# A five-slot ring for raw weights, a ring of its own for down parts, and low parts made three units ahead

## The chip, the cores and the metric

The kernel runs on the eight cores of one Trainium2 chip. Each core works on its own 512 tokens and holds no part of another's work. The metric is the device time in microseconds (us) of the slowest core.

A core has five engines that run their own lists of instructions in order and wait for one another through semaphores: TensorE (PE: matmuls), VectorE (DVE), ScalarE (ACT), GpSimd (POOL), and SyncE (SP), which here only issues DMA transfers.

## The reference

For 16 x 256 tokens of 128 features the reference adds three things, all from the layer-normed input `xn`:

```
xn  = layernorm(x)
out = x + lru(xn) + routed_experts(xn) + shared_expert(xn)
lru(xn):     Bu = B_norm xn;  h_t = lambda * h_(t-1) + Bu_t  (complex, 128 states);  Re(C h) + D xn
routed(xn):  sum over 64 experts of rw[t, e] * (silu(xn Wg_e) * (xn Wu_e)) Wd_e     (88 hidden each)
             rw: sigmoid scores, 4 of 8 groups, 8 of 64 experts, normalised, times 2.5
shared(xn):  (silu(xn Sg) * (xn Su)) Sd                                             (176 hidden)
```

All inputs and outputs are float32.

## The kernel before, in words

The experts are computed densely. Their hidden columns are cut into 46 **units** of 128 (two of 88 for the shared expert), and the units from 2 on lie in 11 **groups** of four: group i holds the units 2+4i to 5+4i. The raw weights of a group (gate, up and down, 128x512 each, called **blocks** 3i, 3i+1 and 3i+2) come in one transfer of 768 KB into `raw_w`, a ring of four groups.

For unit u PE computes **gate(u)** and **up(u)** (lines 930 to 938): three passes each into a PSUM bank, since a float32 product is formed as high weight x high input + low weight x high input + high weight x low input, with parts of type float32r. The parts are made beforehand: ACT casts a raw block to its high part (`block_hi`, line 550), POOL subtracts that from the raw block for the low part (`block_lo`, line 443). Both go by the table `SLOT_OF` (line 271), which names for each block the unit behind which it is made; `w_parts` is a ring of four groups.

Then ACT applies silu to the gate bank, DVE multiplies the up bank by the routing weights (`up`, line 714) and then by the silu (`product`, line 730). **down(u)** (line 940) adds the unit's share to `p_y`, four or five units behind the gates (`DOWN_TRAIL`). For a group in `FULL_GROUPS` it is one float32 matmul of raw weights. For any other group it is split: ACT casts the product to `hid_hi` (`hi(u)`, line 584, two or three units behind its silu), and the rest `hid_lo` is formed on POOL (`lo(u)`, line 477) or, for even units from 16 on, on DVE (`unit_lo`, line 827, behind the next unit's product), where the product then lies in the gate's PSUM bank and blocks that bank until `unit_lo` has read it. Three passes follow, as for gate and up.

From unit 16 on a gate uses one of four banks by u % 4 (line 182), so gate(22) needs what gate(18) used, and gate(31) what gate(27) used.

The recurrence runs beside this, one step behind one unit: POOL's `clamp` of angles behind its unit 15, ACT's `sine` (behind ACT's unit 18), `cosine` and `drive_tables`, POOL's four rotations `re_cos`, `im_sin`, `im_cos`, `re_sin` (behind its units 18, 20, 22 and 23, line 535), DVE's sums `in_re` and `in_im` (behind its up(24) and up(26), line 862), four scans on DVE (units 27 to 29), four more rotations and two more sums, `h_re` and `h_im`. `in_im` waits for `re_sin`. POOL's loop (line 538) takes for each u: `lo(u)`, the blocks of slot u, the step of the recurrence.

SP issues the load of group i as soon as its slot in the ring is free (lines 380 to 390): the gate and up low parts of group i-4 made, and its downs done if it is full, or its down low part made if it is split.

Of the kernel before, what the change touches and what calls it, by code (L numbers as in the profile page):

```python
# [18 lines left out]
F32R = mybir.dt.float32r  # L19
# [5 lines left out]
P = 128  # L25
# [30 lines left out]
def build(nc, x_tok, x_feat, small, shared_down, lru_mats, routed, out):  # L56
# [3 lines left out]
    PG = E // NG  # L60
    R = P // E
    GROUPS, _, KINDS, GU, _ = routed.shape
    SH = shared_down.shape[0]
    SC = shared_down.shape[1]
# [3 lines left out]
    W = GU * P  # L68
# [8 lines left out]

    HI_TRAIL = ((16, 3), (U, 2))
    DOWN_TRAIL = ((7, 7), (10, 6), (11, 5), (15, 4), (40, 5), (U, 4))
    FULL_GROUPS = (0, 1, 4, 6, 8, GROUPS - 1)  # L80
    W_RING = 4
    RAW_RING = 4
    HALF_T = T // 2
    assert D == P and R * E == P and SUB * E <= 512

# [1 line left out]
    with ctx:  # L87
        def sb(name, shape, dt=F32):
            return ctx.enter_context(nc.sbuf_tensor(name, shape, dt))
# [4 lines left out]
        def sem(name):  # L94
            return ctx.enter_context(nc.semaphore(name))
# [33 lines left out]
        raw_lru = sb("raw_lru", [P, 4, P])  # L129
        lru_w = [sb(f"lru_w_{h}", [P, 4, P], F32R) for h in ("hi", "lo")]  # L130
        raw_w = sb("raw_w", [P, RAW_RING, KINDS, W])
        w_parts = [sb(f"w_{h}", [P, W_RING, KINDS, W], F32R) for h in ("hi", "lo")]

        up_w = sb("up_w", [P, UP_RING, T])
        hid = sb("hid", [P, RING, T])
# [22 lines left out]
        def part(k):  # L158
# [63 lines left out]
        g_ready, u_ready, silu_ready, up_ready, hid_ready, hi_ready, lo_ready, y_done = (  # L222
            sem(s) for s in ("g_ready", "u_ready", "silu_ready", "up_ready", "hid_ready", "hi_ready", "lo_ready",
                             "y_done"))
# [13 lines left out]
        def block_part(b, h):  # L238

            i, kind = divmod(b, KINDS)  # L240
            return w_parts[h][:, i % W_RING, kind, :]

        def raw_block(b):
            i, kind = divmod(b, KINDS)
            return raw_w[:, i % RAW_RING, kind, :]

        def unit_weights(u, kind):

            if u >= SC:
                i, c = divmod(u - SC, GU)  # L250
                return [w[:, i % W_RING, kind, c * P:(c + 1) * P] for w in w_parts]
            return [w[:, kind, u * SH:(u + 1) * SH] for w in shared]

        def full_down(u):
# [3 lines left out]
            i, c = divmod(u - SC, GU)  # L258
            return raw_w[:, i % RAW_RING, 2, c * P:(c + 1) * P]

        def last_unit(i):
            return SC + GU * (i + 1) - 1
# [4 lines left out]

        FULL = [u for u in range(U) if u < SC or (u - SC) // GU in FULL_GROUPS]
        SPLIT = [u for u in range(U) if u not in FULL]
        HEAD_BLOCKS = [0, 1, 3, 4, 6, 7]  # L270
        SLOT_OF = {9: 7, 10: 8, 8: 9, 11: 10, 12: 12, 13: 13, 14: 15} | {
            b: (b // KINDS - 1) * GU + b % KINDS + (b // KINDS == GROUPS - 2)
            for b in range(5 * KINDS, BLOCKS) if b % KINDS < 2 or b // KINDS not in FULL_GROUPS}
        LATER_BLOCKS = sorted(SLOT_OF, key=SLOT_OF.get)
        BLOCK_ORDER = HEAD_BLOCKS + LATER_BLOCKS
# [4 lines left out]
        def slot_blocks(u):  # L280
            return [b for b in LATER_BLOCKS if SLOT_OF[b] == u]

        def wait_block_hi(eng, b):
            eng.wait_ge(w_hi_ready, BLOCK_ORDER.index(b) + 1)

        def wait_block_lo(eng, b):
            eng.wait_ge(w_lo_ready, BLOCK_ORDER.index(b) + 1)
# [57 lines left out]
        def wait_part_free(eng, b):  # L345

            i, kind = divmod(b, KINDS)
            if i >= W_RING:
                eng.wait_ge(u_ready if kind < 2 else y_done, last_unit(i - W_RING) + 1)

        def hid_place(u):

# [16 lines left out]
        def _(sp):  # L369
# [10 lines left out]
            for i in range(2, GROUPS):  # L380
                if i >= RAW_RING:

                    for kind in range(2):
                        wait_block_lo(sp, (i - RAW_RING) * KINDS + kind)
                    if i - RAW_RING in FULL_GROUPS:
                        sp.wait_ge(y_done, last_unit(i - RAW_RING) + 1)
# [12 lines left out]
        def _(pool):  # L399
# [43 lines left out]
            def block_lo(b):  # L443
                wait_block_hi(pool, b)
                wait_part_free(pool, b)
                pool.tensor_tensor(block_part(b, 1), raw_block(b), block_part(b, 0).bitcast(F32),  # L446
                                   ALU.subtract).then_inc(w_lo_ready, 1)
# [29 lines left out]
            def lo(u):  # L477
                wait_hi(pool, u)
                pool.tensor_tensor(hid_parts[1][:, u % RING, :], hid[:, u % RING, :],  # L479
                                   hid_parts[0][:, u % RING, :].bitcast(F32), ALU.subtract).then_inc(lo_ready, 1)  # L480
# [57 lines left out]
            for u in range(EARLY, U - GU):  # L538
                if u in POOL_LO:
                    lo(u)  # L540
                for b in slot_blocks(u):
                    block_lo(b)
                if u in between:
                    between[u]()

        @block.scalar
        def _(act):
            act.preload_act_table(ACT.Sigmoid)

            def block_hi(b):  # L550
                act.wait_ge((first_loaded, first_loaded, first_down_loaded)[b] if b < KINDS else raw_loaded[b // KINDS],
                            16)
                wait_part_free(act, b)
                act.copy(block_part(b, 0), raw_block(b)).then_inc(w_hi_ready, 1)  # L554
# [334 lines left out]
        def _(pe):  # L889
# [40 lines left out]
            def gate_and_up(u):  # L930
                for kind, (bank, ready) in enumerate(((GATE_BANK[u], g_ready), (UP_BANK[u], u_ready))):
                    if u >= SC and (u - SC) % GU == 0:
                        wait_block_lo(pe, (u - SC) // GU * KINDS + kind)
                    wait_bank_free(pe, u, bank)
                    three_passes(banks[bank][0:rows(u), :], unit_weights(u, kind), x_parts, True, True).then_inc(
                        ready, 1)
                    if u == RING + 1 and kind == 0:
                        weight_turn()

            def down(u):  # L940
                first, last = u == 0, u == U - 3
                if u in FULL:
                    if u == 0:
                        pe.wait_ge(sdown_loaded, 16)
                    if u == SC:
                        pe.wait_ge(first_down_loaded, 16)
                    if u >= SC + GU and (u - SC) % GU == 0:
                        pe.wait_ge(raw_loaded[(u - SC) // GU], 16)
                    wait_hid(pe, u)
                    pe.matmul(p_y[:, :], full_down(u), hid_place(u), start=first, stop=last).then_inc(y_done, 1)  # L950
                    return
                if (u - SC) % GU == 0:
                    wait_block_lo(pe, (u - SC) // GU * KINDS + 2)
                wait_lo(pe, u)
                moving = [h[:, u % RING, :] for h in hid_parts]
                three_passes(p_y[:, :], unit_weights(u, 2), moving, first, last).then_inc(y_done, 1)
# [40 lines left out]
            def first_gate_and_up():  # L997

                pe.wait_ge(shared_hi_ready, 1)
                for h in range(2):  # L1000
                    pe.wait_ge(x_hi_ready, h + 1)
                    for kind in range(2):
                        pe.matmul(first_banks[kind][:, half(h)], unit_weights(0, kind)[0], x_hi[:, half(h)],
                                  start=False, stop=False)
                pe.wait_ge(small_loaded, 16)
                for h in range(2):
                    logits(h)
                pe.wait_ge(shared_lo_ready, 1)
                for kind in range(2):
                    pe.matmul(first_banks[kind], unit_weights(0, kind)[1], x_hi[:, :], start=False, stop=False)  # L1010
                pe.wait_ge(x_lo_ready, 2)
                for kind in range(2):
                    pe.matmul(first_banks[kind], unit_weights(0, kind)[0], x_lo[:, :], start=False, stop=True).then_inc(
                        (g_ready, u_ready)[kind], 1)
# [68 lines left out]
```

## Time and profile before

| | us |
|---|---|
| median of 3 runs | 119.65 (119.54 to 120.45) |
| the profiled execution, its own time | 119.88 |
| its span on the slowest core (core 2) | 118.1 |
| busy: PE, DVE, POOL, ACT | 112.4, 86.9, 81.3, 63.6 |

The page counts an engine's busy time and its share of the span. The timeline lists instructions with start, duration, engine, line, operation, what is written and read, and in brackets the idle time just before it with what ended it. PE's matmuls overlap: a pass of 512 columns is listed with some 0.39 us, but the next one starts 0.23 us after it, so PE's pace is read from starts. The span runs from the first instruction to the last; the execution's own time is 1.8 us more.

### The profile page before, as it was taken

The numbers are of one execution on the slowest core, as the hardware profiler recorded it, in microseconds if no ns is written. First come the engines' busy times: TensorE is split into PE (matmuls) and PEld (weight loads), VectorE is DVE, ScalarE is ACT, GpSimd is POOL, SyncE is SP. The second block draws the span as 40 slices with busy tenths as digits, with TensorE's granted clock in tenths as the row PEclk, the third lists the DMA queues.
The fourth block names the chain that finished last, engine by engine and source line by source line (L and its number), as shares of the span: only waits on it lengthen the run. The fifth ranks groups of instructions, "written<-read, shape, count | busy, mean of one in ns | idle before, by whom it ended". The sixth has DMA issues, their size and how long they took to land.

```text
span 118.1 us, 1499 instructions; the slowest of 8 cores (116.7 to 118.1 us)
## 1 busy us (share of the span) xinstructions
PE 112.4 (95%) x444; PEld 79.3 (67%) x444; DVE 86.9 (74%) x170; ACT 63.6 (54%) x120; POOL 81.3 (69%) x81
## 2 busy tenths in 40 slices
PE   6999999999999999599999999999999899999990
PEld 2357688566577678388777587876688575788770
DVE  0676994899624679665776899999899579898522
ACT  4038998474153989609837741726763613752100
POOL 4256999999700789997999879870849996553000
PEclk9999999999999999999999999999999999999999
DMA  2999980000250089700000019400034000000002
GB/s 86 124 311 287 330 308 4 0 0 6 29 237 0 0 283 233 289 0 6 0 0 0 0 31 329 176 0 0 6 96 171 0 0 0 0 0 0 0 0 89
DMA packets 2842, 10.12 MB, mean 86 GB/s; under 512 B 315, under 2 KB 1043, under 8 KB 2835
## 3 DMA queue, kind: packets, MB, share of 16 engines
q1 hardware_dynamic: 2835, 10.04, 27.5%
q8 instruction: 3, 0.05, 0.2%
q14 instruction: 4, 0.03, 0.1%
HBM read 9.78 MB, written 0.26 MB: 85 GB/s over the span
## 4 chain that ended last, share of the span: by engine, by line
PE 78%; POOL 11%; issue 4%; DMA 3%; DVE 1%; ACT 1%; SPq 0%; POOLq 0%; DVEq 0%
PE p_y L950 17%; PE p_u L914 8%; PE p_u L916 8%; PE p_u L915 7%; PE p_g L916 6%; PE p_g L915 6%; PE p_g L914 6%; POOL w_lo L446 5%; POOL hid_lo L479 4%; PE p_y L914 3%; PE p_y L916 3%; DMA x_in<-x_tok 3%; PE p_y L915 3%; PE p_s L914 2%; PE p_s L916 2%
## 5 line engine op out<-in xcount | busy, mean ns | idle before, releaser
L446 POOL TENSOR_TENSOR w_lo<-raw_w,w_hi 128x512 fp32r<-128x512 f32 x28 | 37.3, 1349 | 1.7 <-ACT w_hi L554 1.7
L720 DVE TENSOR_TENSOR up_w<-p_u,weight_T 128x512 f32<-128x512 f32 x41 | 28.0, 684 | 14.2 <-PE p_u L916 12.2
L577 ACT ACTIVATE p_g<-p_g 128x512 f32<-128x512 f32 x34 | 19.9, 585 | 22.6 <-PE p_g L916 22.6
L479 POOL TENSOR_TENSOR hid_lo<-hid,hid_hi 128x512 fp32r<-128x512 f32 x13 | 17.1, 1318 | 18.4 <-ACT hid_hi L588 18.4
L950 PE MATMUL p_y<-hid,raw_w 128*128 128x512 f32 x44 | 22.1, 592 | 0.0
L554 ACT CAST w_hi<-raw_w 128x512 fp32r<-128x512 f32 x28 | 17.4, 620 | 5.7 <-DMA raw_w<-routed 5.7
L914 PE MATMUL p_g<-x_hi,w_hi 128*128 128x512 f32 x37 | 20.3, 548 | 0.0
L914 PE MATMUL p_u<-x_hi,w_hi 128*128 128x512 f32 x44 | 17.9, 407 | 1.7 <-POOL w_lo L446 1.7
L735 DVE TENSOR_TENSOR hid<-p_g,up_w 128x512 f32<-128x512 f32 x26 | 17.9, 688 | 1.3 <-DVE up_w L720 0.5
L916 PE MATMUL p_u<-x_lo,w_hi 128*128 128x512 f32 x44 | 17.4, 396 | 0.0
L915 PE MATMUL p_u<-x_hi,w_lo 128*128 128x512 f32 x44 | 17.3, 394 | 0.0
L916 PE MATMUL p_g<-x_lo,w_hi 128*128 128x512 f32 x37 | 14.6, 394 | 0.0
L915 PE MATMUL p_g<-x_hi,w_lo 128*128 128x512 f32 x37 | 14.5, 392 | 0.0
L914 PEld LDWEIGHTS p_u<-x_hi,w_hi 128*128 128x128 f32 x44 | 8.3, 188 | 5.0 <-POOL w_lo L446 3.4
L914 PEld LDWEIGHTS p_g<-x_hi,w_hi 128*128 128x128 f32 x37 | 7.0, 188 | 4.9 <-issue 2.4
L950 PEld LDWEIGHTS p_y<-hid,raw_w 128*128 128x128 f32 x44 | 8.2, 188 | 2.7 <-issue 1.0
L915 PEld LDWEIGHTS p_g<-x_hi,w_lo 128*128 128x128 f32 x37 | 7.0, 189 | 4.3 <-issue 3.4
L916 PEld LDWEIGHTS p_u<-x_lo,w_hi 128*128 128x128 f32 x44 | 8.2, 187 | 2.0
L915 PEld LDWEIGHTS p_u<-x_hi,w_lo 128*128 128x128 f32 x44 | 8.3, 188 | 1.7
L916 PEld LDWEIGHTS p_g<-x_lo,w_hi 128*128 128x128 f32 x37 | 6.9, 187 | 1.6
L914 PE MATMUL p_y<-hid_hi,w_hi 128*128 128x512 f32 x20 | 8.0, 400 | 0.0
L916 PE MATMUL p_y<-hid_lo,w_hi 128*128 128x512 f32 x20 | 7.9, 393 | 0.0
(168 smaller groups left out, 178.6 us busy)
## 6 DMA issues: line engine op xcount, KB each, us to landing
raw_w<-routed SPq DMA_DIRECT2D x10, 768.0 KB, 8.1
raw_w<-routed SPq DMA_DIRECT2D x1, 512.0 KB, 7.1
x_in<-x_tok SPq DMA_DIRECT2D x2, 128.0 KB, 3.2
raw_w<-routed SPq DMA_DIRECT2D x1, 256.0 KB, 8.7
raw_lru<-lru_mats SPq DMA_DIRECT2D x1, 256.0 KB, 8.8
x_res<-x_feat SPq DMA_DIRECT2D x1, 256.0 KB, 12.9
y_feat<-early_up SPq DMA_DIRECT2D x2, 128.0 KB, 1.8
small_in<-small SPq DMA_DIRECT2D x1, 242.0 KB, 5.4
```

Source lines behind the costliest of these rows:

```text
L446: pool.tensor_tensor(block_part(b, 1), raw_block(b), block_part(b, 0).bitcast(F32), ALU.subtract).then_inc(w_lo_ready, 1)
L479: pool.tensor_tensor(hid_parts[1][:, u % RING, :], hid[:, u % RING, :], hid_parts[0][:, u % RING, :].bitcast(F32), ALU.subtract).then_inc( ...
L554: act.copy(block_part(b, 0), raw_block(b)).then_inc(w_hi_ready, 1)
L577: act.activation(early_silus[u][0:rows(u), :] if u < EARLY else gate, gate, ACT.Silu).then_inc(silu_ready, 1)
L720: dve.tensor_tensor(up_w[:, u % UP_RING, :], banks[UP_BANK[u]][:, :], weight_T[:, :], ALU.mult).then_inc(up_ready, 1)
L735: dve.tensor_tensor(hid_place(u), banks[GATE_BANK[u]][:, :], up_w[:, u % UP_RING, :], ALU.mult).then_inc(hid_ready, 1)
L914: pe.matmul(out_, w_hi, m_hi, start=start, stop=False)
L915: pe.matmul(out_, w_lo, m_hi, start=False, stop=False)
L916: return pe.matmul(out_, w_hi, m_lo, start=False, stop=stop)
L950: pe.matmul(p_y[:, :], full_down(u), hid_place(u), start=first, stop=last).then_inc(y_done, 1)
```

## The change

There are four edits.

- `RAW_RING` goes from 4 to 5, so the load of group i waits for group i-5; the load of group 4 waits for nothing.
- The down parts of split groups leave `w_parts` (which keeps gate and up) and get the rings `down_hi` and `down_lo` of three groups. A down part of the fourth split group on waits for the last down of the split group three before it.
- Group 4 leaves `FULL_GROUPS`. Its units 18 to 21 become split: units 18 and 20 get their low part on DVE, 19 and 21 on POOL. Its down block 14 was cast and subtracted before too, though nothing read it.
- POOL makes the blocks of slot u+3 behind `lo(u)` instead of those of slot u, from u = 10 on; at u = 9 it makes the slots 9 to 12. In `SLOT_OF` the blocks 12, 13 and 14 (group 4) move to slots 11, 12 and 13; ACT goes by the slot itself, as before.

```diff
-    FULL_GROUPS = (0, 1, 4, 6, 8, GROUPS - 1)
+    FULL_GROUPS = (0, 1, 6, 8, GROUPS - 1)
+    SPLIT_GROUPS = [i for i in range(GROUPS) if i not in FULL_GROUPS]
+    DOWN_RING = 3
+    POOL_AHEAD = 3
     W_RING = 4
-    RAW_RING = 4
+    RAW_RING = 5
...
-        w_parts = [sb(f"w_{h}", [P, W_RING, KINDS, W], F32R) for h in ("hi", "lo")]
+        w_parts = [sb(f"w_{h}", [P, W_RING, 2, W], F32R) for h in ("hi", "lo")]
+        down_parts = [sb(f"down_{h}", [P, DOWN_RING, W], F32R) for h in ("hi", "lo")]
...
             i, kind = divmod(b, KINDS)
+            if kind == 2:
+                return down_parts[h][:, SPLIT_GROUPS.index(i) % DOWN_RING, :]
             return w_parts[h][:, i % W_RING, kind, :]
...
-                return [w[:, i % W_RING, kind, c * P:(c + 1) * P] for w in w_parts]
+                return [block_part(i * KINDS + kind, h)[:, c * P:(c + 1) * P] for h in range(2)]
...
-        SLOT_OF = {9: 7, 10: 8, 8: 9, 11: 10, 12: 12, 13: 13, 14: 15} | {
+        SLOT_OF = {9: 7, 10: 8, 8: 9, 11: 10, 12: 11, 13: 12, 14: 13} | {
...
-            if i >= W_RING:
-                eng.wait_ge(u_ready if kind < 2 else y_done, last_unit(i - W_RING) + 1)
+            if kind < 2 and i >= W_RING:
+                eng.wait_ge(u_ready, last_unit(i - W_RING) + 1)
+            if kind == 2 and SPLIT_GROUPS.index(i) >= DOWN_RING:
+                eng.wait_ge(y_done, last_unit(SPLIT_GROUPS[SPLIT_GROUPS.index(i) - DOWN_RING]) + 1)
...
                 if u in POOL_LO:
                     lo(u)
-                for b in slot_blocks(u):
-                    block_lo(b)
+                if u < 2 * GU + 1:
+                    slots = [u]
+                elif u == 2 * GU + 1:
+                    slots = range(u, u + POOL_AHEAD + 1)
+                else:
+                    slots = [u + POOL_AHEAD]
+                for slot in slots:
+                    for b in slot_blocks(slot):
+                        block_lo(b)
                 if u in between:
                     between[u]()
```

POOL's list from the clamp (`angles`) to `re_sin` (the second `lru<-lru,gnsin_t`), first before. `w_lo` is a low part of a weight block, `hid_lo` is `lo(u)`, here of units 17 and 23, and the rows on `lru` are the rotations:

```order
L485 TENSOR_SCALAR angles<-angles 128x256
L446 TENSOR_TENSOR w_lo<-raw_w,w_hi 128x512
L479 TENSOR_TENSOR hid_lo<-hid,hid_hi 128x512
L446 TENSOR_TENSOR w_lo<-raw_w,w_hi 128x512 x2
L493 TENSOR_TENSOR lru<-lru,gcos_t 128x512
L446 TENSOR_TENSOR w_lo<-raw_w,w_hi 128x512
L493 TENSOR_TENSOR lru<-lru,gnsin_t 128x512
L446 TENSOR_TENSOR w_lo<-raw_w,w_hi 128x512
L493 TENSOR_TENSOR lru<-lru,gcos_t 128x512
L479 TENSOR_TENSOR hid_lo<-hid,hid_hi 128x512
L493 TENSOR_TENSOR lru<-lru,gnsin_t 128x512
```

The same piece now, with `down_lo` for the low part of a down block:

```order
L493 TENSOR_SCALAR angles<-angles 128x256
L487 TENSOR_TENSOR hid_lo<-hid,hid_hi 128x512
L454 TENSOR_TENSOR w_lo<-raw_w,w_hi 128x512 x2
L501 TENSOR_TENSOR lru<-lru,gcos_t 128x512
L487 TENSOR_TENSOR hid_lo<-hid,hid_hi 128x512
L501 TENSOR_TENSOR lru<-lru,gnsin_t 128x512
L487 TENSOR_TENSOR hid_lo<-hid,hid_hi 128x512
L454 TENSOR_TENSOR w_lo<-raw_w,w_hi 128x512 x2
L501 TENSOR_TENSOR lru<-lru,gcos_t 128x512
L487 TENSOR_TENSOR hid_lo<-hid,hid_hi 128x512
L454 TENSOR_TENSOR down_lo<-raw_w,down_hi 128x512
L501 TENSOR_TENSOR lru<-lru,gnsin_t 128x512
```

Behind the clamp, `re_sin` was the 11th instruction of POOL and is now the 13th: the `hid_lo` of units 19 and 21 are new, and the blocks made here are 18, 19, 21, 22, 23 instead of 15 to 19. Ahead of the clamp the number of instructions from `lo(10)` on stays at ten.

ACT's list from the sine on, first before, where `p_g1`, `p_g2`, `p_g0` and `p_s` are the gate banks of units 20, 21, 22 and of 19 and 23 (silu), and `hid_hi` is `hi(u)`, here of unit 17:

```order
L593 ACTIVATE nsin_t<-angles 128x256
L594 ACTIVATE angles<-angles 128x256
L577 ACTIVATE p_s<-p_s 128x512
L588 CAST hid_hi<-hid 128x512
L600 ACTIVATE cos_t<-angles,cols 128x256
L577 ACTIVATE p_g1<-p_g1 128x512
L554 CAST w_hi<-raw_w 128x512
L607 ACTIVATE gnsin_t<-nsin_t,cols 128x256
L608 ACTIVATE gcos_t<-cos_t,cols 128x256
L577 ACTIVATE p_g2<-p_g2 128x512
L554 CAST w_hi<-raw_w 128x512
```

And now, with `hid_hi` of the units 17, 18 and 19:

```order
L608 ACTIVATE nsin_t<-angles 128x256
L609 ACTIVATE angles<-angles 128x256
L592 ACTIVATE p_s<-p_s 128x512
L603 CAST hid_hi<-hid 128x512
L615 ACTIVATE cos_t<-angles,cols 128x256
L592 ACTIVATE p_g1<-p_g1 128x512
L603 CAST hid_hi<-p_g0 128x512
L569 CAST w_hi<-raw_w 128x512
L622 ACTIVATE gnsin_t<-nsin_t,cols 128x256
L623 ACTIVATE gcos_t<-cos_t,cols 128x256
L592 ACTIVATE p_g2<-p_g2 128x512
L603 CAST hid_hi<-hid 128x512
```

The casts of units 18 and 19 have come in, and the casts of the blocks 18 and 19 (`w_hi`) stand one and two places further back.

## Rows read from the trace of the kernel before

**Rows 1.** The page, part 1: busy time, share of the span, instructions.

```profile
PE 112.4 (95%) x444; PEld 79.3 (67%) x444; DVE 86.9 (74%) x170; ACT 63.6 (54%) x120; POOL 81.3 (69%) x81
```

**Rows 2.** The waits, whole span: who waited for whom, total, times, longest.

```profile
ACT w_hi L554 <- DMA raw_w<-routed: 5.7, 3, 2.7
...
PE p_u L914 <- POOL w_lo L446: 1.7, 2, 1.2
```

**Rows 3.** The waits of SP's DMA queue, same columns.

```profile
SPq L386 <- PE p_y L950: 74.6, 4, 26.2
```

**Rows 4.** Timeline of PE: the two stalls, and starts that give the pace.

```profile
47.28 0.40 PE L916 MATMUL p_g<-x_lo,w_hi 128*128 128x512 f32 x1
48.86 0.50 PE L914 MATMUL p_u<-x_hi,w_hi 128*128 128x512 f32 x1 [1.18 <-POOL w_lo L446]
...
50.35 0.40 PE L914 MATMUL p_s<-x_hi,w_hi 128*128 128x512 f32 x1
...
52.44 0.39 PE L914 MATMUL p_g<-x_hi,w_hi 128*128 128x512 f32 x1
...
56.61 0.39 PE L914 MATMUL p_g<-x_hi,w_hi 128*128 128x512 f32 x1
...
76.25 0.39 PE L914 MATMUL p_s<-x_hi,w_hi 128*128 128x512 f32 x1
...
91.96 0.40 PE L916 MATMUL p_g<-x_lo,w_hi 128*128 128x512 f32 x1
92.86 0.50 PE L914 MATMUL p_u<-x_hi,w_hi 128*128 128x512 f32 x1 [0.51 <-POOL w_lo L446]
```

**Rows 5.** The chain of waits: a full down of unit 18, start, length.

```profile
60.47 0.86 PE p_y L950 x2
```

**Rows 6.** Timeline of POOL: from the first split unit to `re_sin`.

```profile
38.96 1.30 POOL L479 TENSOR_TENSOR hid_lo<-hid,hid_hi 128x512 fp32r<-128x512 f32 x1 [6.98 <-ACT hid_hi L588]
...
52.53 0.40 POOL L485 TENSOR_SCALAR angles<-angles 128x256 f32<-128x256 f32 x1
...
54.80 1.30 POOL L479 TENSOR_TENSOR hid_lo<-hid,hid_hi 128x512 fp32r<-128x512 f32 x1 [0.60 <-ACT hid_hi L588]
...
65.48 1.30 POOL L479 TENSOR_TENSOR hid_lo<-hid,hid_hi 128x512 fp32r<-128x512 f32 x1 [0.65 <-ACT hid_hi L588]
66.73 1.28 POOL L493 TENSOR_TENSOR lru<-lru,gnsin_t 128x512 f32<-128x512 f32 x1
```

**Rows 7.** Timeline of ACT: the sine, the casts of blocks 18 and 19.

```profile
52.97 0.42 ACT L593 ACTIVATE nsin_t<-angles 128x256 f32<-128x256 f32 x1 [3.65 <-POOL angles L485]
...
55.55 0.60 ACT L554 CAST w_hi<-raw_w 128x512 fp32r<-128x512 f32 x1
...
57.38 0.60 ACT L554 CAST w_hi<-raw_w 128x512 fp32r<-128x512 f32 x1
```

**Rows 8.** Timeline of DVE: product(19), `in_re`, `in_im`, scans, product(27).

```profile
54.26 0.69 DVE L735 TENSOR_TENSOR hid<-p_s,up_w 128x512 f32<-128x512 f32 x1 [1.53 <-ACT p_s L577]
...
64.38 1.00 DVE L846 TENSOR_TENSOR lru<-lru 128x512 f32<-128x512 f32 x1
...
68.87 0.95 DVE L846 TENSOR_TENSOR lru<-lru 128x512 f32<-128x512 f32 x1
...
70.94 2.53 DVE L854 TENSOR_TENSOR_SCAN lru<-decay,lru 128x256 f32<-128x256 f32 x2
73.39 0.66 DVE L735 TENSOR_TENSOR hid<-p_s,up_w 128x512 f32<-128x512 f32 x1
...
74.57 0.68 DVE L854 TENSOR_TENSOR_SCAN lru<-decay,lru 128x256 f32<-128x256 f32 x1
```

**Rows 9.** Timeline of DVE: the sum `h_re`.

```profile
87.54 1.62 DVE L846 TENSOR_TENSOR lru<-lru 128x512 f32<-128x512 f32 x1
```

**Rows 10.** Timeline of POOL: the two instructions beside `h_re`.

```profile
87.31 1.29 POOL L479 TENSOR_TENSOR hid_lo<-hid,hid_hi 128x512 fp32r<-128x512 f32 x1 [1.96 <-ACT hid_hi L588]
88.56 1.75 POOL L446 TENSOR_TENSOR w_lo<-raw_w,w_hi 128x512 fp32r<-128x512 f32 x1
```

## The prediction, made blind

> **What bounds the kernel now.** First the page's busy times: PE works 112.4 of 118.1 us [rows 1], so no engine but PE can be the bound over the whole span, and what can be gained is what PE loses. Then the waits: the only engine that PE itself is seen waiting for, once started, is POOL's low part of weights, twice, 1.7 us [rows 2]. The timeline of PE shows both places. Units 19 and 20 start 2.09 us apart, nine passes of 0.232 us. Ahead of up(18) the start comes 1.58 us after the pass before it, so 1.35 are lost, and from there to gate(19) it takes 1.49 for six passes (1.39), so a restart costs another 0.10. Ahead of up(38) it is 0.90, so 0.67 lost, and 0.10 again [rows 4]. Both times the missing thing is the low part of an up block (13 and 28) that stands in POOL's list behind low parts of hidden units that themselves wait for ACT. The reader should also see how tight the recurrence is: DVE starts `in_im` at 68.87 [rows 8], and `re_sin`, which it waits for, ended at 66.73 + 1.28 = 68.01 [rows 6]. That is a reserve of 0.86 us on an engine that PE does not wait for now.
>
> **The fifth raw slot.** SP stands 74.6 us for downs of full groups [rows 3]; most of that goes. ACT waits 5.7 us for such loads [rows 2]. PE's two stalls name POOL, not a load, so I cost this at nothing; its cover is that ACT idles in those places anyway. If a load came late it would cost at most ACT's longest such wait, 2.7 us.
>
> **POOL three units ahead, blocks 12 and 13.** POOL idles 6.98 us ahead of `lo(10)` [rows 6]. The low parts of blocks 11, 12 and 13 now fall into that time, as soon as ACT has cast them. The stall ahead of up(18) goes: -1.45. Blocks 27 and 28 come ahead of `lo(33)`, and the stall ahead of up(38) goes: -0.77.
>
> **Group 4 split.** A full down takes PE 0.86 us [rows 5], a split one three passes, 0.70. Four of them: -0.64. Against that stand four casts on ACT, two low parts on DVE and two on POOL, in the stretch from 52 to 68 us, where POOL idles only 0.60 and 0.65 us [rows 6]. The parts of block 14 were made before as well, so they add nothing. If all this were hidden, the sum would be -2.86 us.
>
> **What is late next, first: gate(22).** ACT's `sine` waits for POOL's clamp; before it did so for 3.65 us [rows 7]. From `lo(10)` at 38.96 to the clamp at 52.53 POOL has ten instructions before and ten after, and `lo(10)` still waits for ACT. So the clamp does not come earlier, and ACT's list behind the sine does not either. Unit 18 is now split with its product in bank p_g0, so gate(22), which needs that bank, waits for DVE's `lo(18)`, and that for the cast `hi(18)`. This cast takes the place of the cast of block 18: 55.55, to 56.15 [rows 7]. `lo(18)` costs DVE some 0.69 (as its product(19) [rows 8]; two operands of the same size), so it ends near 56.9. Gate(22) started at 56.61 before and could start at 55.16 now [rows 4]; it starts near 56.95. **The whole gain of the first stall is spent there**, with 0.45 more including a restart. Behind the four cheaper downs PE is 0.2 ahead of before.
>
> **What is late next, second: `re_sin`.** Behind the clamp it was POOL's 11th instruction and is now the 13th. Before, the 11 ran from 52.93 to 68.01 with 1.25 idle, 1.26 each [rows 6]. Two more: +2.5. The idle time grows too. `lo(17)` still waits for ACT until 54.80, but block 15 no longer stands ahead of it: 1.87 idle for 0.60. The low part of block 18 waits for a cast that now ends near 56.65 (one cast later, about 0.5): 0.6. That of block 19 waits for one that starts at 57.38 + 2 x 0.5 and ends near 59.0: 1.05. Together 3.5 for 1.25, +2.25. So `re_sin` ends 4.8 us later, near 72.8. A low part made three units ahead waits for ACT's cast in ACT's unit u+3, and what stands behind it in POOL's list waits along.
>
> **Who waits for that.** DVE runs in order: behind `in_im` stand product(26), up(27), two scans and product(27). `in_im` starts 4.8 - 0.86 = 3.95 us later, and product(27), which ended at 73.39 + 0.66 = 74.05 [rows 8], ends near 78.0. Gate(31) uses the bank of gate(27) and needs this product. It started at 76.25 [rows 4], so PE stands 1.8 us later there than before. That is without collisions between DVE and POOL, which the rows do show. `h_re` took 1.62 us and ended at 89.16 [rows 9], 0.6 after POOL's next instruction started at 88.56, and that took 1.75 rather than 1.26 [rows 10]: DVE stood until POOL's running instruction was through, then POOL stood for DVE. With POOL busy throughout, `in_re` costs it 0.5. `in_im` is released by the end of `re_sin`, just when POOL goes on to `lo(25)`, so it stands for 1.25 and works 0.6, 1.85 in place of 0.95 [rows 8]. This adds 0.5 + 0.9: gate(31) 3.2 later. The two scans took 2.53 beside a busy POOL, and one beside an idle one 0.68 [rows 8]; they may come down to 1.4, since POOL soon has nothing to do but wait for them. So gate(31) is between 0.6 (no collisions, quick scans) and 3.2 late. I take collisions, which the `h_re` row is nearest to, and half of the scans' saving: 2.6.
>
> The Trainium skill (SBUF — State Buffer, Who interferes with whom) states that a DVE instruction with two SBUF inputs and a POOL instruction that reads SBUF exclude each other for the whole of the one that started first. The row of `h_re` agrees with it (1.62 and 1.75). By the rule alone gate(31) would be 3.2 late and the time 122.3; by the 0.95 that `in_im` took before, 1.8 late and 120.9.
>
> **The sum.** Gate(31) +2.6, the second stall -0.77, two restarts +0.2: +2.0 us on the profiled execution's 119.88, so 121.9. That execution lies 0.23 above the median of the runs shown, 119.65; the changed kernel's median should stand as much lower: **121.7 us**. The rest of the span (four last rotations, the two sums, the join) moves along: the join stands behind all downs but two, so it needs the last state parts only near the end. This case's own range is 119.6 (gate(31) only 0.6 late) to 122.3.
>
> The two new waits of the down ring cost nothing: the cast of block 17 on ACT now waits for down(13), which PE ends near 49.1, while ACT would stand for the clamp until 52.97 in any case.
>
> **The rivals.**
>
> - *All of it is hidden.* POOL has 6.98 us of idle time to give and PE waits for nothing but POOL, which speaks for it. Against it speak the ten instructions ahead of the clamp and the 0.86 of reserve. 119.88 - 2.86 - 0.23 = 116.8. Chance 0.14.
> - *Not slower: gate(22) is late, `in_im` holds nobody.* PE has 2.0 us to spare between the end of product(27) and gate(31) (76.25 - 0.2 - 74.05), and DVE 0.86. So `re_sin` may end as late as 70.9; up to there nothing reaches PE. That happens if POOL's waits for ACT's casts shrink by two of my 3.5 us, say with the clamp some 2 us earlier. Then only the first loss stands: -0.2 - 0.77 + 0.1, 119.0 and 118.8 as a median. Chance 0.22.
> - *DVE does not catch up.* If the last two scans collide as the first two did (another 1.2), product(29) and `lo(30)` are late as well, and gates 33 and 34 wait: 122.9. Chance 0.10.
> - The forecast: 0.54.
>
> That the low parts are in truth not made ahead, because ACT still casts by the old slots, is no rival of its own: the forecast's 3.5 us of idle time on POOL are that.
>
> **How the numbers follow.** About 1% can be told from no change: under 118.45 is faster, over 120.85 slower. The first rival is faster (0.14). The second is within 1% but for its lower edge (0.04 faster, 0.18 same). Of the forecast 0.46 is slower and 0.08 same. The third rival is slower (0.10). Together 0.18, 0.26 and 0.56. The range leaves out the first rival and the upper part of the third: 118.7 to 123.0.
>
> **What would show it.** In the changed kernel's profile: block 13's low part ends by 38 and up(18) follows gate(18) at once; the clamp starts within 0.4 of 52.5; PE waits 1.5 to 2 us for DVE's `hid_lo` ahead of gate(22); `re_sin` ends between 72.3 and 73.6; DVE idles about 4 us ahead of `in_im`; PE waits for DVE's products ahead of gates 30 and 31, and for nothing ahead of up(38). The forecast is wrong if `re_sin` ends before 71, or if PE passes gate(31) with no wait although it is late; the size is wrong if `in_im` takes 1.0 instead of 1.85, or the first two scans 1.4 instead of 2.

## The result, and the profile after

The changed kernel takes **122.57 us** (median of 4 executions, 122.31 to 123.14) against 119.86 for the kernel before on the same chip (4 executions, 119.54 to 120.45). The ratio is 1.023, with an interval of 1.017 to 1.028: slower by about 2.7 us. In the runs below a few executions came out some per cent slower at a lower granted clock (for instance 125.45 us at 0.986); medians count them, ratios and their intervals do not. The profiled execution took 122.44 us with a span of 120.7; before they were 119.88 and 118.1.

The page of the changed kernel, part 1, to be held against [rows 1]:

```profile
PE 111.7 (93%) x448; PEld 80.0 (66%) x448; DVE 88.4 (73%) x172; ACT 66.3 (55%) x124; POOL 83.2 (69%) x83
```

PE works 0.7 us less than before (the four cheaper downs) in a span that is 2.6 us longer. So PE stands longer, and the question is for whom. The waits over the whole span of the changed kernel say it (who waited for whom, total, times, longest):

```profile
POOL w_lo L454 <- ACT w_hi L569: 10.2, 9, 3.1
...
DVE lru L861 <- POOL lru L501: 5.3, 3, 4.3
...
PE p_g L929 <- DVE hid_lo L844: 1.7, 1, 1.7
PE p_g L929 <- DVE hid L750: 1.6, 1, 1.6
...
PE p_s L929 <- DVE hid L750: 1.1, 1, 1.1
```

PE's wait for POOL's low part of weights [rows 2] is gone. In its place stand three waits for DVE, 4.3 us in all. Behind them DVE waits for a POOL rotation, and POOL waits for ACT's casts, 10.2 us in nine places. SP's queue shows that the rings did what they were made for:

```profile
SPq L394 <- PE p_y L965: 31.2, 2, 22.7
SPq L293 <- POOL down_lo L454: 11.1, 2, 10.2
```

That is 31.2 us for 74.6 [rows 3], and 11.1 us for the low parts of down blocks. The page's group of ACT's weight casts (busy us, mean ns of one, idle time before them) shows the same on the other end, 0.3 us for a load instead of 5.7:

```profile
L569 ACT CAST w_hi<-raw_w 128x512 fp32r<-128x512 f32 x22 | 13.7, 623 | 0.3 <-DMA raw_w<-routed 0.3
```

The timeline of PE after, at the two old stalls and the three new ones (start, length, idle time before it and what ended it):

```profile
47.37 0.40 PE L931 MATMUL p_g<-x_lo,w_hi 128*128 128x512 f32 x1
47.60 0.39 PE L929 MATMUL p_u<-x_hi,w_hi 128*128 128x512 f32 x1
...
57.09 0.47 PE L929 MATMUL p_g<-x_hi,w_hi 128*128 128x512 f32 x1 [1.65 <-DVE hid_lo L844]
...
75.96 0.47 PE L929 MATMUL p_g<-x_hi,w_hi 128*128 128x512 f32 x1 [1.56 <-DVE hid L750]
...
79.38 0.50 PE L929 MATMUL p_s<-x_hi,w_hi 128*128 128x512 f32 x1 [1.08 <-DVE hid L750]
...
95.30 0.39 PE L931 MATMUL p_g<-x_lo,w_hi 128*128 128x512 f32 x1
95.53 0.40 PE L929 MATMUL p_u<-x_hi,w_hi 128*128 128x512 f32 x1
```

Up(18) and up(38) now follow their gates at PE's pace, where before PE lost 1.35 and 0.67 [rows 4]. Gate(22) is at 57.09 instead of 56.61, and gate(31) at 79.38 instead of 76.25: 3.13 us late. Behind it a restart and gate(34), which comes late by 0.1, lose another 0.2; then the second stall's 0.76 comes back.

The chain of waits between 54 and 80 us (start, length, engine and line) tells what holds these gates:

```profile
55.64 0.58 ACT hid_hi L603
56.25 0.70 DVE hid_lo L844
...
57.09 0.47 PE p_g L929
...
72.14 1.30 POOL lru L501
...
78.08 0.66 DVE lru L869
78.74 0.59 DVE hid L750
79.38 0.50 PE p_s L929
```

The first three lines are `hi(18)` on ACT, `lo(18)` on DVE and gate(22). The others run from `re_sin` at 72.14 through DVE's sum, scans and product(27) to gate(31). Between the two the view goes from PE to POOL at 62.91, but the rotation that starts there waits for nothing of PE: from 59.16 to 77.62 POOL works through its list without a pause. What made it late are its longer waits for ACT up to 59.16 (1.86, 0.65 and 1.07 us), two instructions more, and 0.5 us for which one of them stood for DVE's `in_re`. POOL's timeline after, in the stretch of [rows 6]:

```profile
52.63 0.40 POOL L493 TENSOR_SCALAR angles<-angles 128x256 f32<-128x256 f32 x1
54.89 1.27 POOL L487 TENSOR_TENSOR hid_lo<-hid,hid_hi 128x512 fp32r<-128x512 f32 x1 [1.86 <-ACT hid_hi L603]
...
56.81 1.29 POOL L454 TENSOR_TENSOR w_lo<-raw_w,w_hi 128x512 fp32r<-128x512 f32 x1 [0.65 <-ACT w_hi L569]
...
59.16 1.29 POOL L454 TENSOR_TENSOR w_lo<-raw_w,w_hi 128x512 fp32r<-128x512 f32 x1 [1.07 <-ACT w_hi L569]
...
72.14 1.29 POOL L501 TENSOR_TENSOR lru<-lru,gnsin_t 128x512 f32<-128x512 f32 x1
73.38 1.29 POOL L487 TENSOR_TENSOR hid_lo<-hid,hid_hi 128x512 fp32r<-128x512 f32 x1
74.64 2.98 POOL L454 TENSOR_TENSOR w_lo<-raw_w,w_hi 128x512 fp32r<-128x512 f32 x2
```

And DVE's, in that of [rows 8]:

```profile
73.46 1.76 DVE L861 TENSOR_TENSOR lru<-lru 128x512 f32<-128x512 f32 x1 [4.28 <-POOL lru L501]
...
76.34 2.40 DVE L869 TENSOR_TENSOR_SCAN lru<-decay,lru 128x256 f32<-128x256 f32 x2
78.66 0.66 DVE L750 TENSOR_TENSOR hid<-p_s,up_w 128x512 f32<-128x512 f32 x1
```

The clamp stands where it stood (52.63 for 52.53), `re_sin` ends at 73.43 for 68.01, and DVE idles 4.28 us for it.

### The profile page after: what moved, and what is told of

Read it like the earlier page. It is cut to its first block, busy times and chain, and to the rows that moved or that the text cites. A ratio compares the mean times of both kernels' runs of the same rounds, so it can differ in the third digit from the quotient of the medians.

```text
span 120.7 us, 1518 instructions; the slowest of 8 cores (119.8 to 120.7 us)
## 1 busy us (share of the span) xinstructions
PE 111.7 (93%) x448; PEld 80.0 (66%) x448; DVE 88.4 (73%) x172; ACT 66.3 (55%) x124; POOL 83.2 (69%) x83
## 4 chain that ended last, share of the span: by engine, by line
PE 75%; POOL 8%; issue 5%; DVE 4%; DMA 3%; ACT 2%; SPq 0%; DVEq 0%; ACTq 0%
PE p_y L965 14%; PE p_u L931 7%; PE p_u L930 7%; PE p_u L929 7%; PE p_g L929 7%; PE p_g L931 6%; PE p_g L930 6%; PE p_y L929 3%; PE p_y L931 3%; PE p_y L930 3%; POOL lru L501 3%; DMA x_in<-x_tok 3%; PE p_s L929 2%; POOL w_lo L454 2%; PE p_s L931 2%
## 5 line engine op out<-in xcount | busy, mean ns | idle before, releaser
L454 POOL TENSOR_TENSOR w_lo<-raw_w,w_hi 128x512 fp32r<-128x512 f32 x22 | 29.4, 1344 | 10.2 <-ACT w_hi L569 10.2
L487 POOL TENSOR_TENSOR hid_lo<-hid,hid_hi 128x512 fp32r<-128x512 f32 x15 | 19.9, 1326 | 7.7 <-ACT hid_hi L603 7.6
L929 PE MATMUL p_g<-x_hi,w_hi 128*128 128x512 f32 x37 | 18.9, 511 | 3.2 <-DVE hid_lo L844 1.7
L965 PE MATMUL p_y<-hid,raw_w 128*128 128x512 f32 x36 | 18.0, 592 | 0.0
L750 DVE TENSOR_TENSOR hid<-p_g,up_w 128x512 f32<-128x512 f32 x24 | 16.5, 687 | 0.7
L569 ACT CAST w_hi<-raw_w 128x512 fp32r<-128x512 f32 x22 | 13.7, 623 | 0.3 <-DMA raw_w<-routed 0.3
L861 DVE TENSOR_TENSOR lru<-lru 128x512 f32<-128x512 f32 x4 | 6.7, 1680 | 5.3 <-POOL lru L501 5.3
L929 PE MATMUL p_y<-hid_hi,down_hi 128*128 128x512 f32 x24 | 9.7, 403 | 0.1
L931 PE MATMUL p_y<-hid_lo,down_hi 128*128 128x512 f32 x24 | 9.4, 393 | 0.0
L930 PE MATMUL p_y<-hid_hi,down_lo 128*128 128x512 f32 x24 | 9.4, 390 | 0.0
```

Of the source, the lines that this page charges most:

```text
L750: dve.tensor_tensor(hid_place(u), banks[GATE_BANK[u]][:, :], up_w[:, u % UP_RING, :], ALU.mult).then_inc(hid_ready, 1)
L861: dve.tensor_tensor(a, a, b, op).then_inc(rotate_sum, 1)
L929: pe.matmul(out_, w_hi, m_hi, start=start, stop=False)
L930: pe.matmul(out_, w_lo, m_hi, start=False, stop=False)
L931: return pe.matmul(out_, w_hi, m_lo, start=False, stop=stop)
```

## The experiments

**The theory.** What the change makes late is set by the order of POOL's list. One chain runs from the clamp through the sine, `hi(18)` and `lo(18)` to gate(22); the other from `re_sin` through `in_im`, the scans and product(27) to gate(31). DVE and POOL standing for each other add to the second. **Rival one:** a part of the change costs time by itself (rings, or the split's extra casts and low parts), wherever the recurrence stands. **Rival two:** the collisions alone are the loss, and the lateness is harmless without them.

### Part by part

**e6_rings_only**: the kernel before with the two rings alone.

```diff
-    RAW_RING = 4
+    RAW_RING = 5
+    DOWN_RING = 3          # and down_parts, block_part, wait_part_free as changed
-        SLOT_OF = {... 12: 12, 13: 13, 14: 15} | {...
+        SLOT_OF = {... 12: 12, 13: 13} | {...     # group 4 stays full, so block 14 has no parts
```

> The kernel before with the five-slot raw ring and the down ring alone (group 4 full, no low parts ahead; the unused parts of block 14 are not made, which takes one instruction off POOL ahead of the clamp and one off ACT). My theory, that the loads were never on the path: the stalls ahead of up(18) and up(38) stay, 119.7, ratio 0.995 to 1.002. Rival, that earlier loads by themselves help: 118.5 or less. Rival, that they disturb: 120.5 or more.

Measured: 119.99 us, ratio 1.000 (0.998 to 1.003). PE's timeline in this kernel:

```profile
49.16 0.50 PE L921 MATMUL p_u<-x_hi,w_hi 128*128 128x512 f32 x1 [1.18 <-POOL w_lo L453]
...
92.94 0.50 PE L921 MATMUL p_u<-x_hi,w_hi 128*128 128x512 f32 x1 [0.51 <-POOL w_lo L453]
```

Both stalls are as before, to the hundredth. Loads were not what PE waited for; the rings cost and give nothing.

**e1_full4**: the changed kernel without the split of group 4.

```diff
-    FULL_GROUPS = (0, 1, 6, 8, GROUPS - 1)
+    FULL_GROUPS = (0, 1, 4, 6, 8, GROUPS - 1)
-        SLOT_OF = {... 12: 11, 13: 12, 14: 13} | {...
+        SLOT_OF = {... 12: 11, 13: 12} | {...
```

> The changed kernel with group 4 full again (and its unused block 14 no longer made). My theory, that the order of POOL's list is what costs: gate(22) no longer waits for a low part and starts near 55.3, two low parts leave POOL's list, re_sin ends near 71 instead of 73.4, but PE is then early and gate(31) still waits for product(27), by about 2 us. Time 119.3, ratio to the kernel before 0.99 to 1.005. Rival, that the split of group 4 is the whole cost: both of PE's old stalls gone and nothing in their place, 117.4, ratio 0.98. Second rival, that the split saves PE its 0.64 and costs nothing: 123.1.

Measured: 119.93 us, ratio 1.000 (0.997 to 1.003). Gate(22) does not wait; `re_sin` ends at 70.62. PE's timeline:

```profile
73.16 0.47 PE L929 MATMUL p_g<-x_hi,w_hi 128*128 128x512 f32 x1 [0.50 <-DVE hid L750]
...
76.57 0.50 PE L929 MATMUL p_s<-x_hi,w_hi 128*128 128x512 f32 x1 [1.08 <-DVE hid L750]
```

So the low parts made ahead take both stalls away and still gain nothing: gate(31) is at 76.57, where it was before at 76.25. And the split, worth -0.64 us by PE's passes alone, costs 2.3% here by what it puts into ACT's and POOL's lists ahead of gate(22) and `re_sin`.

**e7_split_only**: the kernel before with group 4 split, nothing else.

```diff
-    FULL_GROUPS = (0, 1, 4, 6, 8, GROUPS - 1)
+    FULL_GROUPS = (0, 1, 6, 8, GROUPS - 1)
```

> The kernel before with group 4 split and nothing else. My theory: the stall ahead of up(18) stays (1.35), gate(22) waits about 0.4 for lo(18), the four downs give 0.64 back, re_sin ends near 70.3 by two more instructions on POOL, and product(27) then comes about when PE does: 119.9, ratio 0.997 to 1.006. Rival, that the split is the whole cost of the change: 122 or more.

Measured: 121.51 us, ratio 1.010 (1.007 to 1.014). By the ratio this forecast of 1.000 missed by 1.0%, some 1.2 us. Both old stalls stayed, and the two more low parts on POOL made a new one. PE's timeline:

```profile
66.36 0.50 PE L914 MATMUL p_u<-x_hi,w_hi 128*128 128x512 f32 x1 [0.36 <-POOL w_lo L446]
...
83.94 0.48 PE L914 MATMUL p_g<-x_hi,w_hi 128*128 128x512 f32 x1 [0.33 <-DVE hid_lo L829]
```

Up(26) waits for the low part of block 19, which has moved back in POOL's list and took 1.76 us there instead of 1.29: I had costed only the recurrence behind the added instructions, not the weights. DVE idled 1.65 us ahead of `in_im`, which took 1.77, and PE waited at gate(34) as well. Rival one is half right: the split costs time without the rest of the change, but again through POOL's list, and e10 below shows it paying once that list is in another order.

### Lateness or collisions

**e4_pool_stands** and **e5_stands_scans**: the changed kernel, where POOL stands until `in_im` is through before it goes on (e4), and in e5 until the first two scans are through as well.

```diff
+                if u == 25:
+                    after(pool, rotate_sum, ROTATE_SUM, "in_im")
                 if u in POOL_LO:
                     lo(u)
...
+                if u == 25:                       # e5 alone
+                    pool.wait_ge(scan_ready, 2)
                 for slot in slots:
```

> The changed kernel with one wait added: POOL starts lo(25), behind re_sin, only when DVE's in_im has ended. My theory, that in_im stood 1.1 us for POOL's lo(25): in_im takes 0.6 to 0.7 instead of 1.76, gate(31) starts 1.1 earlier, 121.4, ratio to the kernel before 1.013. Rival, that 1.76 is what the sum takes after a wait: in_im stays at 1.7, lo(25) comes 1.7 later, 122.5 or more.

> The kernel of the added wait behind re_sin, with one wait more: POOL starts the low parts of blocks 24 and 25 only when DVE's first two scans have ended. My theory, that the two scans stood for POOL's low parts: they take 1.3 us together instead of 2.44, gate(31) starts 1.1 earlier again, 120.4, ratio to the kernel before 1.003. Rival, that two scans behind each other take 2.4 by themselves: 121.5, ratio 1.013.

Measured: e4 121.52 us, ratio 1.013 (1.008 to 1.017); e5 120.73 us, ratio 1.004 (1.001 to 1.006). DVE's timeline in e4:

```profile
73.61 0.69 DVE L863 TENSOR_TENSOR lru<-lru 128x512 f32<-128x512 f32 x1 [4.27 <-POOL lru L501]
...
75.42 2.44 DVE L871 TENSOR_TENSOR_SCAN lru<-decay,lru 128x256 f32<-128x256 f32 x2
```

and in e5:

```profile
73.47 0.69 DVE L865 TENSOR_TENSOR lru<-lru 128x512 f32<-128x512 f32 x1 [4.27 <-POOL lru L501]
...
75.27 1.37 DVE L873 TENSOR_TENSOR_SCAN lru<-decay,lru 128x256 f32<-128x256 f32 x2
```

PE's timeline at gate(31) in e4:

```profile
78.49 0.50 PE L931 MATMUL p_s<-x_hi,w_hi 128*128 128x512 f32 x1 [1.10 <-DVE hid L752]
```

and at gates 30 and 31 in e5:

```profile
74.90 0.47 PE L933 MATMUL p_g<-x_hi,w_hi 128*128 128x512 f32 x1 [0.48 <-DVE hid L754]
...
77.28 0.50 PE L933 MATMUL p_s<-x_hi,w_hi 128*128 128x512 f32 x1
```

With POOL standing, `in_im` takes 0.69 instead of 1.76 and two scans 1.37 instead of 2.40. Gate(31) moves from 79.38 to 78.49 and 77.28. The collisions are thus 2.1 of the 3.1 us at gate(31), and most of the net loss (ratio 1.004 for 1.023). Rival two falls all the same: with neither collision, `re_sin` is as late as ever (73.44), PE still waits 0.48 at gate(30) and some 0.2 at gate(31), and the kernel is no faster than before, though the two old stalls are gone.

The Trainium skill (SBUF — State Buffer, Who interferes with whom) says that a DVE instruction with two SBUF inputs contends with a GpSimd instruction that reads SBUF, that this contention is an exclusive lock, and that the order of issue decides which of them blocks. These runs agree: only POOL was held, and DVE's times fell by 1.07 and 1.03.

**e2_clamp14** and **e3_rot_first**: the changed kernel with one chain moved forward in POOL's list. In e2 the clamp stands behind unit 14's low parts instead of 15's. In e3 the last three of the four rotations come 1 to 2 units earlier, and those of units 16 to 23 ahead of the unit's weight low parts.

```diff
-            between = {9: gamma, 15: clamp, ...           # e2
+            between = {9: gamma, 14: clamp, ...
...
-            20: im_sin, 22: im_cos, 23: re_sin,           # e3
+            19: im_sin, 20: im_cos, 21: re_sin,
...
+                if 16 <= u < 24 and u in between:
+                    between[u]()
...
-                if u in between:
+                if u in between and not 16 <= u < 24:
                     between[u]()
```

> The changed kernel with one number changed: POOL's clamp stands behind its unit 14 instead of 15, two instructions (2.5 us) earlier. My theory: the sine starts near 50.6, hi(18) and lo(18) are ready before PE comes, gate(22) starts near 55.3 with no wait; re_sin ends near 71, and gate(31) waits some 2.5 us because PE now comes earlier. Time near 119.7, ratio 0.995 to 1.005. Rival, that PE's wait at gate(22) is a cost of its own and the rest stays: 1.8 less than the changed kernel, 120.7, ratio 1.007. Rival, that the clamp does not set gate(22): 122.5.

> The changed kernel with the four rotations earlier in POOL's list: re_cos, im_sin, im_cos and re_sin behind POOL's units 18, 19, 20 and 21 and ahead of the low parts of weights made there; the clamp stays. My theory: gate(22) waits 1.65 as in the changed kernel; re_sin ends near 67.5, DVE does not idle ahead of in_im, gates 30 and 31 start with no wait. Time 1.1 below the kernel before, 118.7, ratio 0.99. Rival, that POOL's low parts, now later, are waited for instead (lo(23) by down(23), block 21 by gate(30)): 120 or more. Rival, that in_im is not what PE's gates 30 and 31 wait for: 122.5.

Measured: e2 120.27 us, ratio 1.001 (0.999 to 1.004); e3 119.84 us, ratio 1.000 (0.997 to 1.002). In e2 the clamp starts at 50.56, and gate(22) does not wait. At gates 30 and 31 PE's timeline has

```profile
73.96 0.47 PE L929 MATMUL p_g<-x_hi,w_hi 128*128 128x512 f32 x1 [1.43 <-DVE hid L750]
...
77.36 0.50 PE L929 MATMUL p_s<-x_hi,w_hi 128*128 128x512 f32 x1 [1.06 <-DVE hid L750]
```

and DVE's timeline, at `in_im`,

```profile
71.44 1.77 DVE L861 TENSOR_TENSOR lru<-lru 128x512 f32<-128x512 f32 x1 [4.12 <-POOL lru L501]
```

so the first chain is cut and the second still holds PE, as the theory has it. The chains are not apart from each other, though: POOL no longer stands 1.86 us for `hi(17)`, whose cast follows the sine, and `re_sin` ends 2.0 us earlier, at 71.41. One number in a table takes back 2.1% of time. In e3 it is the other way round: gates 30 and 31 and `in_im` wait for nothing, and gate(22) waits 1.68. But e3 should have given 118.7 and missed by 1.1. Its PE timeline has a new wait:

```profile
71.77 0.50 PE L931 MATMUL p_y<-hid_hi,down_hi 128*128 128x512 f32 x1 [0.50 <-POOL hid_lo L487]
```

Down(23) waits, as the first rival of this forecast had it, for POOL's `lo(23)`, now behind the rotations and weights made three units ahead. With the restart this costs PE 0.77, most of the 1.1. In POOL's timeline of e3 both the rotation and this low part stood for DVE:

```profile
65.74 1.76 POOL L501 TENSOR_TENSOR lru<-lru,gnsin_t 128x512 f32<-128x512 f32 x1
...
69.96 1.76 POOL L487 TENSOR_TENSOR hid_lo<-hid,hid_hi 128x512 fp32r<-128x512 f32 x1
```

Each is 0.47 longer than the 1.29 of the others. I had moved the recurrence past the hidden low parts and costed only what it was moved ahead of, at the old lengths.

### Both chains forward

**e8_early**: both moves, and low parts two units ahead instead of three for units 21 to 29, to mend what e3 showed.

```diff
-                    slots = [u + POOL_AHEAD]
+                    slots = [u + (2 if 21 <= u < 30 else POOL_AHEAD)]
```

> The changed kernel with POOL's recurrence earlier: the clamp behind unit 14, the four rotations behind units 18, 19, 20 and 21 and ahead of the low parts of weights there, and those low parts two units ahead instead of three from unit 21 to 29. My theory, that the change is sound but for what stands behind what in POOL's list: gate(22), gate(30), gate(31), up(18) and up(38) all start with no wait, 117.3, ratio 0.978 to 0.985. Rival, that something else takes up the gain (lo(23) or lo(25) late, DVE behind): 118.5 or more.

**e9_before_early**: the same two moves in the kernel before, with nothing of the change.

> The kernel before with POOL's recurrence earlier as in the fast version (clamp behind unit 14, the four rotations behind units 18 to 21 and ahead of the low parts of weights there), and nothing of the change. My theory, that the gain of the fast version is the change's own, set free by the earlier recurrence: PE's stalls ahead of up(18) and up(38) stay, 119.7, ratio 0.994 to 1.002. Rival, that the earlier recurrence is itself what makes the fast version fast: 117.5, ratio 0.98.

**e10_early_full4**: e8 without the split of group 4.

> The fast version with group 4 full again. My theory: PE waits for nothing in either, so only the four downs count, 4 x 0.16 = 0.64 more than the fast version: 117.8, ratio 0.980. Rival, that the split costs something beside the early recurrence too: as fast as or faster than 117.1.

Measured: e8 **117.14 us, ratio 0.975 (0.972 to 0.977)**; e9 120.05 us, 1.000 (0.997 to 1.004); e10 117.66 us, 0.979 (0.977 to 0.982). The page of e8, part 1:

```profile
PE 110.6 (96%) x448; PEld 80.2 (70%) x448; DVE 88.1 (77%) x172; ACT 66.0 (57%) x124; POOL 84.5 (73%) x83
```

The waits of e8 over the whole span; behind PE's start these two, at 11.39 and 12.64 us in the first units, are its longest for another engine:

```profile
PE p_u L931 <- POOL w_lo L454: 0.3, 1, 0.3
PE p_g L931 <- POOL w_lo L454: 0.3, 1, 0.3
```

PE's timeline of e8 at gate(22), behind the last pass of a down, with no wait:

```profile
54.99 0.39 PE L933 MATMUL p_y<-hid_lo,down_hi 128*128 128x512 f32 x1
55.22 0.39 PE L931 MATMUL p_g<-x_hi,w_hi 128*128 128x512 f32 x1
```

The two stalls, the split downs and the restarts are all won: 2.98 us less than before, where the prediction's list of gains came to 2.86. POOL's collisions are still there (`re_sin` took 1.75), with nobody waiting. In e9 the moves alone give nothing, since both old stalls stay, as in [rows 4]:

```profile
49.77 0.50 PE L916 MATMUL p_u<-x_hi,w_hi 128*128 128x512 f32 x1 [1.18 <-POOL w_lo L446]
...
93.62 0.50 PE L916 MATMUL p_u<-x_hi,w_hi 128*128 128x512 f32 x1 [0.50 <-POOL w_lo L446]
```

And the split, which cost 2.3% in the changed kernel, gives 0.5% once the recurrence is out of its way (the two intervals just touch). So rival one falls as well: no part of the change costs time by itself, wherever the recurrence stands.

## Why the prediction was right or wrong

The likeliest case of the forecast, slower at 121.7 us, is the one that came, by the path that it named. The time, 122.57, lies in the whole range (118.7 to 123.0), but 0.27 over 122.3, the top that this case gave itself: one term was too small. By its steps:

- **Rings at nothing.** Right (e6: ratio 1.000).
- **The two stalls, -1.45 and -0.77.** Right. Block 13's low part ended by 37.40, before the 38 named. From gate(38) to gate(39) PE now takes 0.76 less.
- **Split downs, -0.64.** About right: 0.56 us between e8 and e10 (0.9747 and 0.9794 of 120).
- **Gate(22), 56.95.** Right: 57.09, with a wait of 1.65. The clamp came at 52.63 and `hi(18)` at 55.64 (55.55 foretold). The gain of the first stall was spent there. Wrong was that PE would then be 0.2 ahead behind the four cheaper downs: it started gate(28) at 70.06 for 69.99, since down(19) stood 0.27 and a restart for POOL's `lo(19)`, which ended at 62.95. That cost nothing, as PE waited at gate(30) in any case.
- **`re_sin`, 72.8, or 73.3 with a collision.** Right, at 73.43, and through the steps given: POOL's idle times were to be 1.87, 0.6 and 1.05, and were 1.86, 0.65 and 1.07.
- **`in_im`, 1.85.** 1.76. That POOL's next instruction goes first was the right reading; e4 shows the other outcome, 0.69.
- **The two scans: the term that was mis-sized.** The prediction gave them half of the possible saving, from 2.53 down to about 1.95, because POOL would soon have nothing to do but wait for them. They took 2.40. POOL had `lo(25)` and two weight low parts in its list behind `re_sin`, three instructions that lasted until 77.62, and the scans started at 76.34, in the middle of them. This was to be read from the order of the list: three instructions behind 73.43, at POOL's pace of 1.26, end no earlier than 77.2. It is 0.45 of the 0.5 by which gate(31) was later than forecast (3.13 instead of 2.6); e5 shows that 1.37 was there to be had with POOL out of the way.
- **Sum.** +2.0 foretold; +2.6 in the profiled executions (3.13 at gate(31), 0.2 behind it, less 0.76), +2.7 in the medians. With the scans at their whole 2.53 the prediction had its 3.2 for gate(31), and 3.13 came.
- **Rivals.** The second rival, not slower because only gate(22) is late, put its limit at a `re_sin` that ends by 70.9. That limit was too generous: in e1 `re_sin` ended at 70.62, and gate(31) came 0.32 later than before all the same. Its working had left out the collision at `in_im`, which took 1.76 in e1 too. It also counted 0.2 us from the end of product(27) to gate(31), which the forecast's 1.8 did not; the changed kernel shows 0.05. The third rival's time, 122.9, is nearer to the measured one than the forecast's, but its mechanism did not come: the last two scans took 0.68 and 0.67 with POOL idle, and gate(34) lost 0.1 to `lo(30)`.

Not seen at all was that the loss sat in the places of the clamp and the rotations in POOL's list, which can be moved: the second rival named "the clamp some 2 us earlier" as its condition; e2 made just that and came to the time before, not to the rival's 118.8, as `re_sin` still ended at 71.41.

What stays open: whether three units ahead would do as well as two in units 21 to 29 of e8, and whether low parts made ahead need the rings. Neither was tried apart.

## What to carry to other kernels

Work that is made ahead on an in-order engine moves everything behind it, so list what stands behind it with the slack of each, and move the tight chain forward in the same edit: here the change alone cost 2.3%, the move alone gave nothing, and both gave 2.5%. Count the instructions that stand in the list behind a releasing one before taking that engine as idle. A wait that goes from the profile is a gain only as far as the next late result, so read the slack of the second and third in line as well.

## What the runs showed of the hardware that was not expected

How regular the price of a collision is. `in_im`, released by a POOL instruction with another right behind it, took 1.76 us in the changed kernel and in e1, and 1.77 in e2 and e7; with POOL held it took 0.69 in e4 and e5. Two scans took 2.31 (e3) to 2.80 (e9) beside POOL's work, 1.37 with POOL held (e5) and 1.26 in e10, where POOL stood idle for the first 0.8 of them, so scans collide as the sums do. When POOL is the one that stands, its instruction of 1.29 us takes 1.76 (e3).
